# Three sweeps over an 8192 x 8192 matrix: the third sweep opened in another order, and its operand's rounding moved to GpSimd

### What does this kernel compute?

```python
def reference(x, adj, weights, bias, t):          # x (8192, 64), adj (8192, 8192), all float32
    T0, T1 = x, adj @ x
    T2 = 2 * (adj @ T1) - T0
    T3 = 2 * (adj @ T2) - T1
    out = T0 @ weights[0] + T1 @ weights[1] + T2 @ weights[2] + T3 @ weights[3] + bias
    y = layernorm(x + out, axis=-1)
    Ay = adj @ y
    outer = 0.01 * sum(y * Ay, axis=1, keepdims=True)
    return layernorm(y + (1.0 - 0.1 * y - outer), axis=-1)
```

### What does the change do?

The ten opening blocks stand in a new order: two diagonal blocks, the four blocks of column 0, then the other four. Turns of the sums of rows 0 to 2 are put between them. Before y of a row overwrites `raw`, VectorE now waits for that row's own column in the opening, and does so just ahead of the write. The pairs wait for y alone (`s_y`). The rounded y and its rest are made by GpSimd, and the split blocks of the third sweep wait for them (`s_y_operand`).

```diff
--- before.py
+++ after.py
@@ -97,7 +97,6 @@
 
     open_rows: list = field(default_factory=list)
     opening: list = field(default_factory=list)
-    held: list = field(default_factory=list)
     pairs: list = field(default_factory=list)
     down3: list = field(default_factory=list)
 
@@ -184,9 +183,10 @@
     p.down = down_rows(nb)
     p.up = up_rows(nb, p.down[-1])
     p.open_rows = [Row(DOWN3, r) for r in range(OPEN)]
-    p.opening = [Block(r, c, "plain") for r in range(1, OPEN) for c in range(r, 0, -1)]
-    p.held = [Block(r, 0, "plain") for r in range(OPEN)]
-    p.pairs = [Pair(*sorted(p.held[2 * j:2 * j + 2], key=lambda b: half_of(b.r))) for j in range(2)]
+    p.opening = [Block(r, c, "plain") for r, c in ((1, 1), (2, 2), (0, 0), (1, 0), (2, 0), (3, 0), (2, 1), (3, 3), (3, 2),
+                                                   (3, 1))]
+    held = [b for b in p.opening if b.c == 0]
+    p.pairs = [Pair(*sorted(held[2 * j:2 * j + 2], key=lambda b: half_of(b.r))) for j in range(2)]
     p.pairs += [pair(j, c) for c in (1, 2) for j in range(2)]
     p.down3 = down3_rows(nb)
     p.closing = [pair(4, c) for c in range(10, nb)]
@@ -242,7 +242,7 @@
     for c, b in enumerate(p.x_quarters):
         at = max(0, 4 * c - 2) + c
         loads.insert(at, (b, loads[at][1]))
-    for b in p.opening + p.held + p.pairs:
+    for b in p.opening + p.pairs:
         use(b)
     for row in p.down3:
         use_row(row)
@@ -356,6 +356,9 @@
         s_again = sem("s_again")
         s_x_operand = sem("s_x_operand")
         s_operand = sem("s_operand")
+        s_y = sem("s_y")
+        s_y_high = sem("s_y_high")
+        s_y_operand = sem("s_y_operand")
         s_turn_a = sem("s_turn_a")
         s_turn_d = sem("s_turn_d")
         s_again_in = sem("s_again_in")
@@ -393,7 +396,11 @@
 
         def operands_of(sweep, c):
 
-            return {DOWN: c + 1, UP2: 2 * nb - c, DOWN3: 2 * nb + c + 1}[sweep]
+            return {DOWN: c + 1, UP2: 2 * nb - c}[sweep]
+
+        def open_count(r, c=None):
+
+            return max(b.number for b in p.opening if (b.r == r if c is None else b.c == c)) + 1
 
         def ended(row):
 
@@ -513,11 +520,10 @@
             gather(p.up[-1])
             post(p.up[-1])
             for r in range(OPEN):
-                gather_bank(p.open_rows[r].sums, p.held[r].number + 1, open_bank(r))
-                if r == 2:
-                    deviation(0, 1)
-            for r in range(1, OPEN):
-                deviation(r, 1)
+                gather_bank(p.open_rows[r].sums, open_count(r), open_bank(r))
+                if r >= 1:
+                    deviation(r - 1, 1)
+            deviation(OPEN - 1, 1)
             for row in p.down3:
                 row_steps(row)
             gather(p.down3[-1])
@@ -557,7 +563,12 @@
                 nc.gpsimd.tensor_tensor(operand[:, r, :, 1, 0, :], raw[:, r], operand[:, r, :, 0, 0, :],
                                         ALU.subtract).then_inc(s_x_operand, 1)
             for r in range(nb):
-                pool.wait_ge(s_operand, operands_of(DOWN3, r))
+                pool.wait_ge(s_y, r + 1)
+                if r < nb - 1:
+                    nc.gpsimd.tensor_copy(operand[:, r, :, 0, 1, :], raw[:, r]).then_inc(s_y_high, 1)
+                    pool.wait_ge(s_y_high, r + 1)
+                    nc.gpsimd.tensor_tensor(operand[:, r, :, 1, 1, :], raw[:, r], operand[:, r, :, 0, 1, :],
+                                            ALU.subtract).then_inc(s_y_operand, 1)
                 nc.gpsimd.tensor_scalar(total[:, r], raw[:, r], 1.0 - B_CONST, F_CONST, ALU.mult, ALU.add
                                         ).then_inc(s_kept, 1)
 
@@ -577,7 +588,9 @@
                     pe.wait_ge(s_low, n + 1)
                     if row.sweep == DOWN:
                         once(s_x_operand, "x", 2 * b.c + 2)
-                    once(s_operand, "operand", operands_of(row.sweep, b.c))
+                    once(s_operand, "operand", operands_of(UP2, 0) if row.sweep == DOWN3 else operands_of(row.sweep, b.c))
+                    if row.sweep == DOWN3:
+                        once(s_y_operand, "y_operand", b.c + 1)
                     for t in range(g * half, (g + 1) * half):
                         part = slice((t - g * half) * wide, (t - g * half + 1) * wide)
                         rounded = operand[:, b.c, t, 0].rearrange("p s f -> p (s f)")
@@ -598,13 +611,13 @@
                                             start=first and t < 2, stop=False, skip_group_check=True)
                 return last
 
-            started = set()
+            started, opened = set(), set()
 
             def multiply_pair(b):
 
                 for one in (b.low, b.high):
                     pe.wait_ge(s_slot[one.slot], one.landed)
-                    once(s_operand, "operand", operands_of(DOWN3, one.c))
+                    once(s_y, "y", one.c + 1)
                 for t in range(tiles):
                     for one, part in ((b.low, low), (b.high, high)):
                         last = nc.tensor.matmul(group_bank(one.r // 2, part), raw[:, one.c, t, :],
@@ -631,7 +644,8 @@
 
                 pe.wait_ge(s_slot[b.slot], b.landed)
                 once(s_raw, "raw", nb - b.c)
-                bank, first = open_bank(b.r), b.c == b.r
+                bank, first = open_bank(b.r), b.r not in opened
+                opened.add(b.r)
                 multiply_plain(raw[:, b.c], b, bank[low], bank[high], first, first).then_inc(s_plain, 1)
 
             def open_row(row, before):
@@ -677,7 +691,7 @@
                 if row.sweep == DOWN:
                     pe.wait_ge(s_taken, row.sums.turn + 1)
                 else:
-                    once(s_operand, "operand", operands_of(DOWN3, row.r))
+                    once(s_y, "y", row.r + 1)
                 source = v2_raw if row.sweep == DOWN else raw[:, row.r]
                 multiply_plain(source, row.items[-1], acc[high, row.place, :], side[low, side_of(row), :], False, True
                                ).then_inc(s_again, 1)
@@ -738,17 +752,11 @@
             for row in p.up:
                 row_steps(row, p.down[row.r - 1] if row.r >= nb - 2 else None)
 
-            multiply_open(p.opening[0])
-            turn(p.up[-1])
-            for b in p.opening[1:]:
+            turns = {1: p.up[-1], 4: p.open_rows[0], 5: p.open_rows[1], 8: p.open_rows[2]}
+            for n, b in enumerate(p.opening):
+                if n in turns:
+                    turn(turns[n])
                 multiply_open(b)
-            multiply_open(p.held[0])
-            multiply_open(p.held[1])
-            turn(p.open_rows[0])
-            multiply_open(p.held[2])
-            multiply_open(p.held[3])
-            turn(p.open_rows[1])
-            turn(p.open_rows[2])
             multiply_pair(p.pairs[0])
             turn(p.open_rows[3])
             for b in p.pairs[1:]:
@@ -798,7 +806,8 @@
                 return nc.vector.tensor_tensor(operand[:, r, :, 1, side_no, :], value, operand[:, r, :, 0, side_no, :],
                                                ALU.subtract)
 
-            def normalise(n, rows, to):
+            def normalise(n, rows, to, plain=None):
+
 
                 part = h[:, 0:rows]
                 nc.vector.tensor_reduce(out=stat[:, 0, 0:rows], in_=part, op=ALU.add, axis=AX_X)
@@ -813,6 +822,8 @@
                 dve.wait_ge(s_std, n + 1)
                 nc.vector.reciprocal(stat[:, 0, 0:rows], stat[:, 1, 0:rows])
                 dve.drain()
+                if plain:
+                    dve.wait_ge(s_plain, plain)
                 return nc.vector.tensor_tensor(to, part, stat[:, 0, 0:rows].unsqueeze(3).broadcast_to(
                     [P, rows, tiles, feat]), ALU.mult)
 
@@ -850,15 +861,7 @@
                     nc.vector.tensor_tensor(h[:, 0], h[:, 0], turned[:, bank, :, feat:P], ALU.add
                                             ).then_inc(s_taken, 1)
                     dve.drain()
-                    if r == 0:
-                        dve.wait_ge(s_plain, p.held[-1].number + 1)
-                    last = normalise(r, 1, raw[:, r:r + 1])
-                    if r < nb - 1:
-                        dve.drain()
-                        nc.vector.tensor_copy(operand[:, r, :, 0, 1, :], raw[:, r])
-                        dve.drain()
-                        last = rest_of(r, 1, raw[:, r])
-                    last.then_inc(s_operand, 1)
+                    normalise(r, 1, raw[:, r:r + 1], open_count(r, r) if r < OPEN else None).then_inc(s_y, 1)
 
             def late(row):
                 if row.sweep == UP2:
```

### Where does the old version spend its time?

How to read it: one execution, slowest core, us unless ns; L and a number is a source line. 1 busy time by engine, 2 the same in 40 slices (tenths; PEclk the granted TensorE clock), 3 DMA queues, 4 the chain that set the end, 5 groups by cost and what they waited for, 6 DMA issues and landing times.

```text
span 1741.8 us, 18680 instructions
## 1 busy us (share of the span) xinstructions
PE 1647.9 (95%) x7396; PEld 1041.1 (60%) x7396; DVE 1069.3 (61%) x1185; ACT 824.5 (47%) x893; POOL 61.2 (4%) x71
## 2 busy tenths in 40 slices
PE   8988899999999999799999999999999999999885
PEld 5533345556666666578888885455566655666432
DVE  2211244456677777689898894477656766668255
ACT  2101233344566566577777774245444544466110
POOL 1000000001101100000000000000000000000000
PEclk9999999999999999899999999999999999999999
DMA  9899999999999987699999998899999999999996
GB/s 315 342 420 422 421 421 421 420 422 421 421 419 397 371 325 316 258 344 360 380 374 379 372 377 362 339 393 395 401 421 421 421 421 421 421 420 422 421 422 268
DMA packets 94871, 674.51 MB, mean 387 GB/s; under 512 B 10816, under 2 KB 12864, under 8 KB 12864
## 3 DMA queue, kind: packets, MB, share of 16 engines
q1 hardware_dynamic: 92192, 671.13, 95.1%
q10 hardware_dynamic: 2592, 2.20, 0.4%
HBM read 671.19 MB, written 2.10 MB: 387 GB/s over the span
## 4 chain that ended last, share of the span: by engine, by line
PE 80%; DMA 13%; DVE 4%; ACT 2%; DVEq 1%; issue 1%; SPq 0%; ACTq 0%
PE acc L585 18%; PE acc L589 18%; PE acc L587 18%; DMA a_ring<-a_blocks 13%; PE acc L597 9%; PE spare L610 6%; PE side L597 3%; PE side L610 2%; DVE a_low L786 2%; ACT a_high L443 1%; PE turned L610 1%; PE turned L661 1%; PE turned L707 1%; PE spare L707 1%; PE turned L691 1%
## 5 line engine op out<-in xcount | busy, mean ns | idle before, releaser
L786 DVE TENSOR_TENSOR a_low<-a_ring,a_high 128x1024 fp32r<-128x1024 f32 x708 | 852.8, 1237 | 326.6 <-ACT a_high L443 309.8
L443 ACT ACTIVATE a_high<-a_ring 128x1024 fp32r<-128x1024 f32 x708 | 734.6, 1057 | 452.3 <-DMA a_ring<-a_blocks 253.3
L585 PE MATMUL acc<-a_high,operand 128*128 128x512 f32 x1416 | 567.5, 401 | 35.0 <-DVE a_low L786 27.3
L589 PE MATMUL acc<-a_high,operand 128*128 128x512 f32 x1416 | 556.2, 393 | 0.0
L587 PE MATMUL acc<-a_low,operand 128*128 128x512 f32 x1416 | 555.8, 392 | 0.0
L585 PEld LDWEIGHTS acc<-a_high,operand 128*128 128x128 f32 x1416 | 268.2, 189 | 129.2 <-DVE a_low L786 51.2
L597 PE MATMUL side<-a_ring,raw 128*64 128x512 f32 x696 | 311.3, 601 | 0.0
L597 PE MATMUL acc<-a_ring,raw 128*64 128x512 f32 x640 | 298.9, 602 | 4.1 <-DMA a_ring<-a_blocks 4.0
L589 PEld LDWEIGHTS acc<-a_high,operand 128*128 128x128 f32 x1416 | 268.0, 189 | 58.1
L587 PEld LDWEIGHTS acc<-a_low,operand 128*128 128x128 f32 x1416 | 268.6, 190 | 52.8
L597 PEld LDWEIGHTS acc<-a_ring,raw 128*64 128x64 f32 x640 | 81.2, 137 | 150.5 <-issue 133.2
(11 more groups left out here) (82 smaller groups left out, 610.9 us busy)
## 6 DMA issues: line engine op xcount, KB each, us to landing
a_ring<-a_blocks SPq DMA_DIRECT2D x638, 1024.0 KB, 12.8
a_ring<-x_cols SPq DMA_DIRECT2D x4, 512.0 KB, 8.7
out<-total ACTq DMA_DIRECT2D x8, 256.0 KB, 9.4
w_all<-weights ACTq DMA_DIRECT2D x1, 64.0 KB, 5.8
bias_all<-bias ACTq DMA_DIRECT2D x1, 32.0 KB, 8.7
```

The source lines that it names most:

```text
L443: act.activation(a_high[:, n % HALVES, :], a_ring[:, b.slot, part], ACT.Copy).then_inc(s_high, 1)
L585: nc.tensor.matmul(acc[:, row.place, :], rounded, a_high[:, n % HALVES, part], start=first and t == 0, stop=False, skip_group_check=True)
L589: last = nc.tensor.matmul(acc[:, row.place, :], rest, a_high[:, n % HALVES, part], start=False, stop=False, skip_group_check=True)
L786: nc.vector.tensor_tensor(a_low[:, n % HALVES, :], a_ring[:, b.slot, part], a_high[:, n % HALVES, :], ALU.subtract).then_inc(s_low, 1)
```

### What were the times without the change?

| what | value |
|---|---|
| time, median of 3 runs | 1741.78 us (1741.56 to 1742.67) |
| time of the profiled execution | 1743.61 us |
| its span | 1741.8 us |
| TensorE (PE) busy | 1647.9 us, 95% |
| VectorE (DVE) busy | 1069.3 us, 61% |
| ScalarE (ACT) busy | 824.5 us, 47% |
| GpSimd (POOL) busy | 61.2 us, 4% |
| moved by DMA | 674.51 MB, mean 387 GB/s |
| GB/s in slices 25 to 40 of 40 (43.5 us each) | 362 339 393 395 401 421 421 421 421 421 421 420 422 421 422 268 |
| chain that ended last | PE 80%, DMA 13%, DVE 4%, ACT 2% |

### What happened to the run time?

New time over old: 0.9977, so close to no change.

The changed kernel took 1736.84 us (median of 8 runs, 1736.46 to 1741.26) against 1741.63 us before (8 runs, 1740.21 to 1743.29). The ratio is 0.9977, with a 95% interval of 0.9966 to 0.9988: 0.23% faster, about 4.0 us (2.1 to 5.8 by the interval). The medians themselves lie 4.8 us apart; the ratio, with its interval, is what the text goes by. The profiled execution of the changed kernel took 1741.26 us, 4.4 us above its median, with a span of 1739.5 us. It came to the opening of the third sweep 1.87 us later than the trace of before (1068.52 us against 1066.65), so the two traces are compared by their distance from that point. From there to the end of the span it is 675.15 us before and 670.98 us after: 4.17 us less, which agrees with the timed runs.

What follows compares the result with a forecast made beforehand. The prediction took the DMA queues as the bound, their idle time being what can be won. From 1741.8 us it took 4.2 for the queues' shorter hole and 0.4 for GpSimd's rounding, giving 1737.2 us, range 1734.4 to 1739.8.

Steps and rivals of the forecast that it cites:

- The time: Whole kernel: 1737.2 us, 1734.4 to 1739.8; faster by over 0.2% at 0.73, within 0.2% at 0.22, slower at 0.05.
- The queues set the end, not TensorE: Around the opening: what can be won is the DMA queues' idle time, and the shift of about 4.2 us should reach the end.
- The length of the queues' stop: In the opening: the queues' hole moves to about 1075 to 1082, 7 us in place of 10.8, none under the first pair.
- What carries it: In the opening: column 0 third to sixth, row 0's y ready for the first pair, remaining blocks through five slots; about 4.2 us.
- GpSimd's share: Rounding on GpSimd takes two operations and two drains off each row's chain on VectorE; 0.4 us in the sum.
- TensorE's own saving: At the first pair: TensorE gains its 2.95 us wait for row 0's y plus 1.9 us of slow pair, 4.8 us.
- The 1.9 us: First pair: 5.35 us at a granted clock of 0.66, where a pair later takes 3.46; 1.9 us more.
- The rival, VectorE and GpSimd in each other's way: Eleven later rows: GpSimd's work and VectorE's subtractions hold each other up, 0.5 us or more a row, ending at 1743; no separate chance.

### Why was the prediction right in its time, and where it gave the gain to the wrong part?

The main cause: before the change, the first pair of blocks multiplied with y came late while the ring was full, so that the DMA queues stood still for 10.8 us, and at 421 GB/s everywhere from 1300 to 1700 us they never make such time good. The change lets the first pair end 4.4 us sooner, counted from the start of the opening (28.1 us before, 23.7 after). The queues move 326 GB/s in place of 287 over the 45 us around it, worth 4.2 us, and the kernel became 4.0 us faster (ratio 0.9977, 0.9966 to 0.9988). What made the pair late was a wait of VectorE's that stood ahead of the arithmetic of row 0 and not only ahead of its write: with that wait alone moved, and nothing else changed, the kernel before was 5.2 us faster (0.9970, 0.9958 to 0.9982).

- **The time.** Forecast were 1737.2 us and, as the likeliest outcome, faster by over 0.2%; measured, 1736.84 us and 0.23%. The interval (0.12% to 0.34%) shows that it is faster, not that it is so by over 0.2%.
- **The queues set the end, not TensorE.** The forecast took the idle time of the queues as what reaches the end. It held. The same 3.23 us of extra TensorE work cost nothing that the runs can show behind the opening's pairs (ratio 0.9972), where the queues are behind and slots are free, and took back the whole gain ahead of the first pair (0.9997), where held slots keep the queues waiting. The traces of the two kernels and of six variants, ranked by what the queues moved from 1065 to 1110, stand nearly in the order of their times.
- **The length of the queues' stop.** Forecast was a stop of 7 us, from about 1075 to 1082, with TensorE busy under it. Measured were 7.1 us, from about 1077 to 1084, in a trace that came to the opening 1.87 us later than that of before, so its place was as forecast too.
- **What carries it: this step failed.** The forecast gave the gain to the new order: column 0 early, so that y of row 0 is ready, and the other blocks run through five slots. The order was not needed. With the order put back and all else kept, the kernel took 1736.07 us (0.9966). The kernel before with one wait moved, from ahead of the sums of row 0 to ahead of the write of its y, took 1736.68 us (0.9970). The forecast named the block that this wait is for, but passed over that the wait moved behind the sums, though it is in the diff. In the kernel before VectorE sat 2.68 us in it, with the turned sums at hand, and then needed 3.8 us for sums, root, write and rounding before the pair could start. The moved wait alone leaves the queues' stop 6.95 us long, under the pair, and the whole change 7.1 us, ahead of it. Whether the new order would do by itself, with the wait at its old place, was not tried. An estimate from the traces says that it would: in the changed kernel column 0 is done at 1081.2, and the 3.8 us of VectorE's work, all put behind that, would end at 1085.0, ahead of the first pair at 1088.79. So the order may be enough, but it is not needed.
- **GpSimd's share was mis-sized where it stands alone.** The forecast put it at 0.4 us. On top of order and wait it is small indeed: 0.9982 without it, 0.9977 with it, intervals overlapping. Alone on the kernel before it is worth 3.3 us (0.9981), as it shortens TensorE's stop by 0.87 us (2.95 to 2.08), and in the trace of that kernel the clock did not fall in the pair behind it, which then took 3.65 us in place of 5.35. Whether the shorter stop kept the clock up, or chance did, these traces do not show. Order with wait gave 3.1 us, rounding alone 3.3 us, both together 4.0: the parts seem not to add up, as they shorten the same stop, but their intervals (1.6 to 4.7, 1.4 to 5.1, 2.1 to 5.8 us) are too wide for the times to prove it.
- **TensorE's own saving** was forecast at 2.95 + 1.9 = 4.8 us, and measured at 4.4: the wait and the slow pair went (5.35 to 3.43), but the ten blocks with the turns put singly between them took 0.45 us more (20.27 in place of 19.82). The 1.9 us are the least sure term: they come from a fall of the clock in one execution, and in these traces other stops of 2.90 us passed without one.
- **The rival, VectorE and GpSimd in each other's way,** did not come about. GpSimd's three operations took 1.32, 1.59 and 1.26 us beside VectorE's subtractions, 4.2 us together where 4 were forecast, against 0.40, 0.73 and 0.40 us in the opening, where VectorE makes no such subtractions. VectorE paid next to nothing that the sums can show: its 708 subtractions sum to 854.4 us after and 852.8 before, 1.6 us more in all, 1239 ns in the mean against 1237. The Trainium skill, SBUF — State Buffer, section "Who interferes with whom", says that a VectorE instruction with two SBUF inputs contends with a GpSimd instruction that reads SBUF. By that rule the longer GpSimd times agree; that it is nearly all on GpSimd's side is what these traces show.

These two lines of the page, of before and of the changed kernel, carry the point on VectorE's subtractions (line, engine, operation, count, then busy us, mean ns, and idle time before with what ended it):

```profile
L786 DVE TENSOR_TENSOR a_low<-a_ring,a_high 128x1024 fp32r<-128x1024 f32 x708 | 852.8, 1237 | 326.6 <-ACT a_high L443 309.8
```

```profile
L794 DVE TENSOR_TENSOR a_low<-a_ring,a_high 128x1024 fp32r<-128x1024 f32 x708 | 854.4, 1239 | 340.4 <-ACT a_high L450 324.3
```

What stays open: whether the new order costs anything against the old one (0.9977 and 0.9966, overlapping intervals). The traces lean that way, as the queues moved 326 GB/s in the new order and 337 in the old. Open too is how often the clock fell at the first pair in the kernel before, as only one of its executions was traced: where it did not, the first pair ended up to 1.9 us sooner, by the two lengths of a pair.

### What carries over to other kernels?

When a kernel is bound by its DMA queues, look for the stretch in which they stand, ask which use frees the next slot, and follow what that use waits for; time lost there reaches the end (here 3.23 us of work cost about 3.5), and the same work a little later may cost nothing. Put a wait that protects a buffer just ahead of the write that needs it, not ahead of the arithmetic that only leads up to it: here that was one moved line for 0.30% (0.18% to 0.42%), no worse within the intervals than the 0.23% (0.12% to 0.34%) of the new order of ten blocks with the same wait and the rounding on another engine. And when several edits shorten the same wait, time them apart before crediting one, for their gains need not add.

### What did the runs show of the hardware?

TensorE's granted clock has two levels in these traces: 1.00, which is 2.4 GHz, and 0.50, which is 1.2 GHz. Behind the stops ahead of the first pair, of 0.33, 1.19 and 2.08 us in one trace each of three kernels, it stayed at 1.00, and the pair took 3.65 us. Behind the 2.95 us of the kernel before it was 0.50 from 1091 to 1093, 0.66 on average from 1090 to 1095, and the pair took 5.35 us. It is tempting to read from this that a longer stop brings the lower level. The rest of the same traces does not bear it out: stops of one length end both ways. Two stops of the kernel before, each shown by the matmul that ended it (its idle time in brackets) and by the 5 us behind it:

```profile
106.38 0.50 PE L585 MATMUL acc<-a_high,operand 128*128 128x512 f32 x1 [2.90 <-DVE a_low L786]
106.40:111.40 5.00, 5.00 (x14) 3.48 (x16) 1.06 (x1) 0.00 (x0) 0.00 (x0) 0.66 1.01 421
...
218.20 0.50 PE L585 MATMUL acc<-a_high,operand 128*128 128x512 f32 x1 [2.89 <-DVE a_low L786]
218.20:223.20 5.00, 5.00 (x22) 4.11 (x23) 4.74 (x5) 4.02 (x4) 0.00 (x0) 1.00 1.01 419
```

And two of the kernel with the wait alone moved, where the shorter stop brought the lower level and the longer one did not:

```profile
254.86 0.50 PE L585 MATMUL acc<-a_high,operand 128*128 128x512 f32 x1 [1.96 <-DVE a_low L786]
254.80:259.80 5.00, 4.94 (x15) 3.93 (x16) 4.37 (x5) 3.56 (x4) 0.00 (x0) 0.66 1.02 424
...
1141.69 0.50 PE L585 MATMUL acc<-a_high,operand 128*128 128x512 f32 x1 [3.33 <-DVE a_low L786]
1141.70:1146.70 5.00, 5.00 (x22) 2.91 (x24) 3.54 (x3) 1.75 (x3) 0.20 (x1) 1.00 1.02 418
```

So a stop costs itself and sometimes a stretch of slow matmuls behind it, at the first pair 5.35 us in place of 3.43; for stops of 1.96 to 3.33 us their length alone did not decide whether. The Trainium skill, TensorE: Matmul & The Clock Gate, section "What's actually happening", names the same two levels and ties the lower one to idleness. The traces agree on the levels, and each fall quoted here came behind a stop.
